# A decoder layer on one core: where its three phases begin to split weights, where a gate and two resets stand in the scan, and the order of two steps of VectorE in the experts

## The chip, the cores and the metric

The kernel runs on one core of a Trainium2 chip. Its engines run programs of their own and meet at semaphores: TensorE (PE, with its weight loads PEld), VectorE (DVE), ScalarE (ACT), GpSimd (POOL), and SyncE (SP), which issues the DMAs. The metric is the device time of one execution, in microseconds (us). Before the change it is 4578.73 (median of three runs, 4569.02 to 4586.21).

## The reference

A batch of 16 rows of 256 tokens and 512 channels goes through three sublayers, each with a residual and a layer norm behind it:

```python
x = layernorm(x + mamba(x))
x = layernorm(x + cross_attention(x, ctx, ctx, mask))
x = layernorm(x + feed_forward(x))
```

Mamba projects x to 2 x 1024 channels (`W_in`), convolves one half over 4 tokens, and runs a scan with 16 states for each of the 1024 channels:

```python
def step(h, inp):
    d_t, B_t, C_t, x_t = inp
    dA = jnp.exp(d_t[..., None] * A)
    h = dA * h + d_t[..., None] * B_t[:, None, :] * x_t[..., None]
    y = jnp.einsum('bds,bs->bd', h, C_t)
```

`y + xc * D` is multiplied by `silu(z)`, the gate, and projected by `W_out`. Cross attention has 16 heads of 32. The feed-forward part is a dense layer of 2048 plus 2048 experts, of which 8 are chosen for each of 4 heads by the sums of two top-8 lists (product keys): `silu(x . down * softmax(scores))` weighs rows of `up`.

## The kernel before, in words

The kernel is three functions, one for each sublayer, which run one after the other with a barrier between: `mamba_phase`, `cross_phase`, `expert_phase`. In each, every engine has a block with a prologue and a loop over the 16 rows (`steps`; the rows between the first and last two stand in a hardware loop of two rows a turn).

**Split weights.** Products with float32 weights and inputs are made of float16 parts. ACT writes the high part (a scaled copy), DVE the low part (`value * scale - high`), and `split_product` (L36, its matmuls have line L40) multiplies the parts. So a tile goes DMA, ACT, DVE, PE.

**mamba_phase.** SP loads x of row 0, the four chunks of `w_in` (a semaphore each, `win_loaded`; they are staged in the tile `h`), then seven smaller weights and `w_out`; these eight count up `w_loaded`. x of the next row goes into the same tile `x_stage` when DVE has made the low part of the one before. In the prologue ACT (from L371) and DVE (from L484) first wait for all eight of `w_loaded`, do what the small weights need (`a_neg`, `conv_w`, the eight `skip` tiles L561), and split then: x (ACT L412, DVE L556), `w_in` (ACT L444, DVE L566). PE waits for `w_loaded`, `set_up` and `y_skip` ahead of its first product. The groups of the first row follow (`first_groups`): PE `win`, ACT `empty` (L382), DVE `convolve` (L497).

In the loop a row has 32 units (256 tokens, four states and 128 channels each). ACT makes `decay` (L437), POOL the input `h = u * b` (L621), DVE the scan (L545). Then `h` is multiplied by C: by DVE (L552), or by POOL (L630) in the units whose number modulo 8 is 1, 4 or 6. PE sums over the states into `y_acc` (L328). POOL runs three units behind with its product, PE four behind. Between the units DVE does other steps, by a table of unit numbers in `step`: the gate (L514) in units 15, 20, 30 and 5 of the next row; in unit 13 the low part of x for the row after the next (`low_x`, L556); `reset` (L508, it waits for POOL's `make_u`, L641) in units 6 and 14, and 26 and 30 for the next row.

**cross_phase.** SP loads ctx, the weights k, v, q and o (`stage_loaded`, staged in `w_stage`), x, and the biases; x, the biases and the mask count up `w_loaded`. ACT and DVE wait for `w_loaded` ahead of everything, then split ctx and the four weights (ACT L977, L1015; DVE L1086); PE waits for `w_loaded`, all four low parts and `set_up`. The first group is k, which ACT takes out of PSUM with its bias (L989).

**expert_phase.** In the prologue ACT splits `w_query` (L1637), then empties x's transposes; DVE makes both low parts of x (L1848), then that of `w_query` (L1868). A row has eight slots. The order of PE is a list (`plan`): in slot j the masks 2j+1 (`reach_ps`, L1520), the transposes `wt` of the experts' weights of slot j-2 (L1506), the dense product `down`, in slots 3 and 7 the transposes `reach` (L1489), masks 2j+2 and `up`, in slots 0 to 2 groups for the next row (`xt`, `q`, `sim`), the product `dot` of x with the experts' down rows, and `experts` of slot j-2. The groups xt, q, sim, reach and wt share one PSUM bank, `turn_ps`: each waits until the one before it in the list has been emptied (`bank_freed`).

For `wt` that is by ACT (L1613, the high part) and then DVE's `low_w` (L1861). DVE's slot is

```python
keep_half(b, p, s, 0); low_hid(b, s); keep_half(b, p, s, 1)
low_w(b, s - 2)          # of the row before in slots 0 and 1
weigh_quarter(b, p, s)   # act_w * dot, L1806; in slots 3 and 7 first tail, L1802
```

(here in one line each), and then, in slot 2 from the second row on, `add_stats` (L1815 to L1821), and in every slot a part of `choose`: the top-8 lists and the one-hot tiles for the half row to come (L1683 to L1775). `keep_half` (L1788) compares PE's masks. After `weigh_quarter` ACT takes silu (L1625) and POOL adds the heads (`add_heads`, L1952 and L1957) and makes the products of the exponentials (`ex`, L1942).

## Time and profile before

| | |
|---|---|
| median of three runs | 4578.73 us |
| profiled execution | 4568.72 us |
| its span (first to last instruction) | 4566.9 us |
| busy in the span | PE 90%, DVE 86%, POOL 71%, ACT 52% |
| mean granted clock of TensorE | 0.968 |
| instructions | 71571 |

The span is what the engines' rows cover; the execution's own time is 1.8 us more. The busy shares are means over three phases with different limits: the mamba phase goes to about 2006 us, the cross phase to about 2800, the experts to the end. An engine's idle time counts only where the work that ends last waits for it; so the rows below are of single phases.

### The profile page before, as it was taken

Reading aid. Unit: us, or ns where it says so; the run is one execution under the profiler, and the core shown is the slowest. Engines: PE = TensorE matmul, PEld = TensorE weight load, DVE = VectorE, ACT = ScalarE, POOL = GpSimd, SP = SyncE. Lnnn points to the kernel's source line nnn. Section 1 sums busy time; section 2 is a strip of 40 time slices with the busy share of each in tenths; the row PEclk is TensorE's granted clock in tenths of the full one; section 3 lists DMA queues with packets and bytes.
Section 4 is the critical chain, followed back from the end, with each engine's and each line's share of the span. In section 5 each row is a group of like instructions: output and inputs, shape, how many; then the busy total and the mean of one; then the engine's idle time right before and its main releaser. Section 6 shows DMA issues by size and latency. Waiting matters only on the chain. (4 is left out here: it accounts for less than half of the span.)

```text
span 4566.9 us, 71571 instructions
## 1 busy us (share of the span) xinstructions
PE 4093.4 (90%) x24960; PEld 2777.1 (61%) x24960; DVE 3916.6 (86%) x5620; ACT 2375.8 (52%) x4702; POOL 3249.5 (71%) x1560
## 2 busy tenths in 40 slices
PE   4898889999889888859999995999999999999998
PEld 3666667666666666636666663555555555555554
DVE  4999999999999999947777776889898989898996
ACT  4666666666666666626555553334343434343443
POOL 2999999999999999933334343666666666666665
PEclk8999999999999999979999997999999999999999
DMA  3111111111111111122222224223222322232222
GB/s 109 47 49 41 50 44 49 43 47 50 52 43 51 52 52 47 47 79 84 75 103 83 106 77 155 93 88 102 89 97 89 98 91 97 89 100 93 97 90 73
DMA packets 96642, 344.46 MB, mean 75 GB/s; under 512 B 10051, under 2 KB 10819, under 8 KB 95045
## 3 DMA queue, kind: packets, MB, share of 16 engines
q1 hardware_dynamic: 96324, 340.16, 21.7%
q8 instruction: 208, 3.41, 0.3%
q14 instruction: 110, 0.89, 0.1%
HBM read 297.66 MB, written 42.47 MB: 74 GB/s over the span
## 5 line engine op out<-in xcount | busy, mean ns | idle before, releaser
L621 POOL TENSOR_TENSOR h<-u,b_all 128x1024 f32<-128x1024 f32 x512 | 1195.7, 2359 | 12.5 <-PE y_acc L328 12.5
L437 ACT ACTIVATE decay<-delta,a_neg 128x256 f32<-128x256 f32 x2048 | 853.2, 463 | 651.1 <-DVE h L552 522.2
L328 PE MATMUL y_acc<-h,ident 128*128 128x256 f32 x4096 | 989.3, 393 | 127.1 <-POOL h L630 86.5
L328 PEld LDWEIGHTS y_acc<-h,ident 128*128 128x128 f32 x4096 | 786.4, 196 | 291.6 <-POOL h L630 100.6
L545 DVE TENSOR_TENSOR_SCAN decay<-decay,h 128x1024 f32<-128x1024 f32 x320 | 730.9, 2284 | 26.1 <-ACT decay L437 26.1
L1952 POOL TENSOR_TENSOR act_w<-act_w 128x1024 f32<-128x1024 f32 x128 | 315.6, 2466 | 500.4 <-ACT act_w L1625 500.4
L1189 POOL TENSOR_TENSOR e<-e,inv 128x1024 f32<-128x1024 f32 x128 | 242.3, 1893 | 488.2 <-DVE inv L1069 488.2
L630 POOL TENSOR_TENSOR h<-h,c_all 128x1024 f32<-128x1024 f32 x192 | 464.9, 2421 | 80.6 <-DVE h L545 80.6
L40 PE MATMUL front<-x_t,w_in 128*128 128x256 f16 x3072 | 382.3, 285 | 108.6 <-DVE conv L497 63.2
L1942 POOL TENSOR_TENSOR ex<-exp_xy 128x2048 f32<-128x2048 f32 x128 | 466.5, 3644 | 1.2 <-issue 1.2
L545 DVE TENSOR_TENSOR_SCAN h<-decay,h 128x1024 f32<-128x1024 f32 x192 | 438.2, 2282 | 31.7 <-ACT decay L437 30.8
L1788 DVE SCALAR_TENSOR_TENSOR act_w<-reach_ps,ex 128x512 f32<-128x512 f32 x512 | 328.7, 683 | 144.4 <-PE reach_ps L1520 122.5
L40 PEld LDWEIGHTS front<-x_t,w_in 128*128 128x128 f16 x3072 | 310.8, 102 | 183.4 <-DVE conv L497 74.7
L552 DVE TENSOR_TENSOR h<-decay,c_all 128x1024 f32<-128x1024 f32 x320 | 391.8, 1224 | 14.4
L1625 ACT ACTIVATE act_w<-act_w 128x2048 f32<-128x2048 f32 x128 | 244.7, 1912 | 278.8 <-DVE act_w L1806 278.7
L40 PE MATMUL out_ps<-w_ffn,hid_parts 128*128 128x512 f16 x1536 | 356.9, 383 | 0.0
L40 PE MATMUL up_ps<-f_x_t,w_ffn 128*128 128x256 f16 x3072 | 356.3, 272 | 0.0
L40 PE MATMUL out_ps<-up_e,w_exp 128*128 128x512 f16 x1536 | 352.5, 379 | 3.4 <-DVE w_exp L1861 3.4
L1006 ACT ACTIVATE e<-score_ps,shift,scale_b 128x256 f32<-128x256 f32 x512 | 283.7, 564 | 137.1 <-DVE shift L1064 137.1
L40 PE MATMUL dot_ps<-down_t,f_x_t 128*128 128x512 f16 x1536 | 352.5, 379 | 0.0
L1613 ACT ACTIVATE w_exp<-f_turn_ps 128x512 f16<-128x512 f32 x128 | 76.1, 595 | 494.5 <-PE f_turn_ps L1506 494.5
L40 PEld LDWEIGHTS up_ps<-f_x_t,w_ffn 128*128 128x128 f16 x3072 | 298.5, 98 | 55.6
(190 smaller groups left out, 6904.5 us busy)
## 6 DMA issues: line engine op xcount, KB each, us to landing
w_ffn<-w_late_parts SPq DMA_DIRECT2D x128, 1024.0 KB, 5.0
b_all<-bc SPq DMA_DIRECT2D x64, 512.0 KB, 3.8
c_all<-bc SPq DMA_DIRECT2D x64, 512.0 KB, 4.6
piece<-in_w_late SPq DMA_DIRECT2D x32, 512.0 KB, 4.4
w_late_parts<-piece_parts SPq DMA_DIRECT2D x32, 512.0 KB, 3.0
x_stage<-in_x_t SPq DMA_DIRECT2D x16, 512.0 KB, 5.6
x_tok<-in_x_tok SPq DMA_DIRECT2D x16, 512.0 KB, 3.4
x<-x_tok SPq DMA_DIRECT2D x16, 512.0 KB, 2.7
```

Source lines behind the costliest of these rows:

```text
L40: mm = nc.tensor.matmul(out, lhs(a, c), rhs(b, c), start=(start and c == 0 and n == 0), stop=(stop and c == chunks - 1 and n == 2), skip_g ...
L328: mm = nc.tensor.matmul(y_acc[m // 2 % 2][:, m % 2, :], ident[:], h[:, h_slot(p, unit), s, :], start=False, stop=(unit % 8 == 7 and s == H ...
L437: last = nc.scalar.activation(decay[unit % NDECAY][:, s, :], delta[:, p, m, :], ACT.Exp, scale=a_neg[:, m, s0 + s:s0 + s + 1])
L545: nc.vector.tensor_tensor_scan(flat_h if on_pool(unit) else flat, flat, flat_h, 0.0, ALU.mult, ALU.add).then_inc(scan_done, 1)
L552: nc.vector.tensor_tensor(hu, a[:], c_all[:, s0:s0 + HS, :], ALU.mult).then_inc(hc_ready, 1)
L621: nc.gpsimd.tensor_tensor(h[:, h_slot(p, unit)], ub, b_all[:, s0:s0 + HS, :], ALU.mult).then_inc(bu_ready, 1)
L630: nc.gpsimd.tensor_tensor(hu, hu, c_all[:, s0:s0 + HS, :], ALU.mult).then_inc(ph_ready, 1)
L1006: ins = nc.scalar.activation(e[:, u % 4, n, :], score_ps[u % 2][:, n, :], ACT.Exp, bias=shift[:, p, u, n:n + 1], scale=scale_b[:, p, 0, qt ...
L1625: nc.scalar.activation(act_w[:, i % 2], act_w[:, i % 2], ACT.Silu).then_inc(silu_ready, 1)
L1788: ins = nc.vector.scalar_tensor_tensor(out=act_w[:, i % 2, hh].rearrange("p x y -> p (x y)"), in0=reach_ps[k][:], scalar=TOP + 0.5, in1=ex ...
L1942: nc.gpsimd.tensor_tensor(ex[:, i % 2], exp_xy[:, t, :, q * QX:(q + 1) * QX].unsqueeze(3).to_broadcast([P, PH, QX, NK]), exp_xy[:, t, :, X ...
L1952: nc.gpsimd.tensor_tensor(w[:, 0:2], w[:, 0:2], w[:, 2:4], ALU.add).then_inc(half_ready, 1)
```

## The change

It has five parts.

1. The prologue of `mamba_phase`: ACT and DVE split x and `w_in` first and wait for `w_loaded` behind that; `a_neg`, `conv_w`, the `skip` tiles and the second row's x come after the splits. PE's waits for `w_loaded`, `set_up` and `y_skip` move from its start to the first `xdbl` group.
2. DVE's loop in `mamba_phase`: the first gate of a row goes from unit 15 to 13, ahead of `low_x`; the next row's resets from units 26 and 30 to 28 and 31.
3. The prologue of `cross_phase`: ACT and DVE wait for `w_loaded` behind the splits, and PE's groups of the first row wait only for the weight that they use.
4. The prologue of `expert_phase`: the first `xt` is emptied ahead of the split of `w_query`, and the low part of `w_query` stands between the two low parts of x.
5. DVE's loop in `expert_phase`: `weigh_quarter` stands ahead of `low_w`.

```diff
@@ mamba, PE
-            pe.wait_ge(w_loaded, 16 * 8)
             pe.wait_ge(w_lo, KD)
-            pe.wait_ge(set_up, N_SET_UP)
-            pe.wait_ge(y_skip, MI)
...
+                if kind == "xdbl":
+                    pe.wait_ge(w_loaded, 16 * 8)
+                    pe.wait_ge(set_up, N_SET_UP)
+                    pe.wait_ge(y_skip, MI)
                 make(kind, b, b % 2, i, front[bank])
@@ mamba, ACT
-            act.wait_ge(w_loaded, 16 * 8)
-            nc.scalar.activation(a_neg[:], a_neg[:], ACT.Exp).then_inc(a_ready, 1)
-            act.wait_ge(a_ready, 2)
-            act.wait_ge(set_up, N_SET_UP)
...
+            act.wait_ge(w_loaded, 16 * 8)
+            nc.scalar.activation(a_neg[:], a_neg[:], ACT.Exp).then_inc(a_ready, 1)
             high_x(1, 1)
+            act.wait_ge(conv_step, 1)
             for kind, b, i, bank in first_groups:
...
+            act.wait_ge(a_ready, 2)
             for unit in range(2):
                 decays(0, 0, unit)
@@ mamba, DVE
             low_x(0, 0)
-            low_x(1, 1)
             for c in range(KD):
                 dve.wait_ge(w_hi, c + 1)
...
+            dve.wait_ge(w_loaded, 16 * 8)
+            nc.vector.tensor_scalar(conv_w[:], conv_w[:], UNSCALE, None, ALU.mult).then_inc(conv_step, 1)
...
+            for m in range(MI):
+                nc.vector.tensor_scalar(skip[:, m, :], ident[:], d_skip[:, m:m + 1], None, ALU.mult).then_inc(y_skip, 1)
+            low_x(1, 1)
...
-                    if unit in (15, 20, 30):
-                        gate(b, p, {15: 0, 20: 1, 30: 2}[unit])
+                    if unit in (13, 20, 30):
+                        gate(b, p, {13: 0, 20: 1, 30: 2}[unit])
                     if unit == 13 and ahead(b, 2):
                         low_x(b + 2, p)
...
-                    if unit in (26, 30) and ahead(b, 1):
-                        reset(b + 1, 1 - p, (unit - 26) // 4)
+                    if unit in (28, 31) and ahead(b, 1):
+                        reset(b + 1, 1 - p, (unit - 28) // 3)
@@ cross, PE
-            pe.wait_ge(w_loaded, 16 * 5)
-            pe.wait_ge(split_lo, len(weights))
-            pe.wait_ge(set_up, 3)
...
+                if is_zero(b):
+                    pe.wait_ge(*{"xt": (set_up, 3), "k": (split_lo, 1), "v": (split_lo, 2), "q": (split_lo, 3),
+                                 "o": (split_lo, 4)}[kind])
@@ cross, ACT
-            act.wait_ge(w_loaded, 16 * 5)
...
                 nc.scalar.activation(w[:, 0], w_stage[:, n], ACT.Copy, scale=W_SCALE).then_inc(split_hi, 1)
+            act.wait_ge(w_loaded, 16 * 5)
@@ cross, DVE
-            dve.wait_ge(w_loaded, 16 * 5)
...
                 low_part(split_hi, n + 1, w[:, 1], w_stage[:, n], w[:, 0], split_lo, W_SCALE)
+            dve.wait_ge(w_loaded, 16 * 5)
@@ experts, ACT
-            act.wait_ge(w_staged, 16)
...
                 if kind in ("xt", "q", "sim", "up", "reach"):
                     empty(kind, 0, 0, i)
+                if (kind, i) == ("xt", 0):
+                    act.wait_ge(w_staged, 16)
...
@@ experts, DVE
-            for i in range(TT):
-                low_x(0, 0, i)
+            low_x(0, 0, 0)
             dve.wait_ge(stage_hi, 1)
...
+            low_x(0, 0, 1)
...
                     keep_half(b, p, s, 1)
+                    weigh_quarter(b, p, s)
                     if s >= 2:
                         low_w(b, s - 2)
                     elif not first:
                         low_w(b - 1, QS + s - 2)
-                    weigh_quarter(b, p, s)
```

How the instructions stand on the engines, at the three places of which the prediction speaks:

DVE at the start of `mamba_phase`, before (a_neg, conv_w, skip, then the low parts of x and of w_in, staged in h):

```order
L485 TENSOR_SCALAR a_neg<-a_neg 128x128 [waits a_ready]
L487 TENSOR_SCALAR conv_w<-conv_w 128x32 [waits w_loaded]
L561 TENSOR_SCALAR skip<-ident,d_skip 128x128 [waits set_up,conv_step]
L561 TENSOR_SCALAR skip<-ident,d_skip 128x128 x7
L556 SCALAR_TENSOR_TENSOR x_t<-x_stage,x_t 128x1024 [waits x_hi] x2
L566 SCALAR_TENSOR_TENSOR w_in<-h,w_in 128x2048 [waits w_hi] x4
L497 SCALAR_TENSOR_TENSOR conv<-front,conv_w,conv 128x253 [waits conv_first]
```

and with the change:

```order
L549 SCALAR_TENSOR_TENSOR x_t<-x_stage,x_t 128x1024 [waits x_hi]
L555 SCALAR_TENSOR_TENSOR w_in<-h,w_in 128x2048 [waits w_hi] x4
L558 TENSOR_SCALAR conv_w<-conv_w 128x32 [waits w_loaded]
L561 TENSOR_SCALAR a_neg<-a_neg 128x128 [waits a_ready,conv_step]
L565 TENSOR_SCALAR skip<-ident,d_skip 128x128 [waits set_up]
L565 TENSOR_SCALAR skip<-ident,d_skip 128x128 x7
L549 SCALAR_TENSOR_TENSOR x_t<-x_stage,x_t 128x1024 [waits x_hi]
L490 SCALAR_TENSOR_TENSOR conv<-front,conv_w,conv 128x253 [waits conv_first]
```

The low parts of x and `w_in` stand first and wait for ACT's high parts alone; the wait for `w_loaded` stands behind them.

DVE in the mamba loop, units 12 to 15 of a row, before (the scan is printed as the SCALAR_TENSOR_TENSOR of decay and h, the low part of x as x_t, the gate as xc):

```order
L545 SCALAR_TENSOR_TENSOR h<-decay,h 128x1024 [waits bu_ready,decay_ready]
L556 SCALAR_TENSOR_TENSOR x_t<-x_stage,x_t 128x1024 [waits x_hi]
L545 SCALAR_TENSOR_TENSOR decay<-decay,h 128x1024 [waits bu_ready,decay_ready]
L552 TENSOR_TENSOR h<-decay,c_all 128x1024 [waits scan_done]
L508 MEMSET delta 128x2 [waits u_ready]
L545 SCALAR_TENSOR_TENSOR h<-decay,h 128x1024 [waits bu_ready,decay_ready]
L514 TENSOR_TENSOR xc<-y_acc,z_silu 128x512 [waits z_ready,y_mm]
L545 SCALAR_TENSOR_TENSOR decay<-decay,h 128x1024 [waits bu_ready,decay_ready]
L552 TENSOR_TENSOR h<-decay,c_all 128x1024 [waits scan_done]
```

and with the change:

```order
L538 SCALAR_TENSOR_TENSOR h<-decay,h 128x1024 [waits bu_ready,decay_ready]
L507 TENSOR_TENSOR xc<-y_acc,z_silu 128x512 [waits z_ready,y_mm]
L549 SCALAR_TENSOR_TENSOR x_t<-x_stage,x_t 128x1024 [waits x_hi]
L538 SCALAR_TENSOR_TENSOR decay<-decay,h 128x1024 [waits bu_ready,decay_ready]
L545 TENSOR_TENSOR h<-decay,c_all 128x1024 [waits scan_done]
L501 MEMSET delta 128x2 [waits u_ready]
L538 SCALAR_TENSOR_TENSOR h<-decay,h 128x1024 [waits bu_ready,decay_ready]
L538 SCALAR_TENSOR_TENSOR decay<-decay,h 128x1024 [waits bu_ready,decay_ready]
L545 TENSOR_TENSOR h<-decay,c_all 128x1024 [waits scan_done]
L538 SCALAR_TENSOR_TENSOR decay<-decay,h 128x1024 [waits bu_ready,decay_ready]
```

The gate went from behind the scan of unit 14 to behind that of unit 12, and ahead of the low part of x, which has the scan of unit 13 behind it.

DVE in slot 7 of the experts, before (low_w, tail, weigh_quarter and the first of choose):

```order
L1788 SCALAR_TENSOR_TENSOR act_w<-reach_ps,ex 128x512 [waits mask_made]
L1788 SCALAR_TENSOR_TENSOR act_w<-reach_ps,ex 128x512
L1861 SCALAR_TENSOR_TENSOR w_exp<-f_turn_ps,w_exp 128x512 [waits f_w_hi]
L1802 TENSOR_TENSOR tail_w<-tail_w,dot_ps 128x256 [waits f_dot_made]
L1806 TENSOR_TENSOR act_w<-act_w,dot_ps 128x2048 [waits p_ready]
L1683 MEMSET kept 128x32 [waits f_sim_emptied]
L1686 MAX best<-sim 128x8 x8
```

with the change:

```order
L1786 SCALAR_TENSOR_TENSOR act_w<-reach_ps,ex 128x512 [waits mask_made]
L1786 SCALAR_TENSOR_TENSOR act_w<-reach_ps,ex 128x512
L1800 TENSOR_TENSOR tail_w<-tail_w,dot_ps 128x256 [waits f_dot_made]
L1804 TENSOR_TENSOR act_w<-act_w,dot_ps 128x2048 [waits p_ready]
L1859 SCALAR_TENSOR_TENSOR w_exp<-f_turn_ps,w_exp 128x512 [waits f_w_hi]
L1681 MEMSET kept 128x32 [waits f_sim_emptied]
L1684 MAX best<-sim 128x8 x8
```

and PE in the same slot, before (wt, down, reach, up; with the change its rows are the same but for the line numbers):

```order
L1506 MATMUL f_turn_ps<-f_ident,w_tok 128x128 [waits w_ready,f_wt_emptied]
L1506 MATMUL f_turn_ps<-f_ident,w_tok 128x128 x3
L40 MATMUL out_ps<-w_ffn,hid_parts 128x512 [waits f_hid_lo]
L40 MATMUL out_ps<-w_ffn,hid_parts 128x512 x11
L1489 MATMUL f_turn_ps<-f_ident_b,reach 96x128 [waits hot_ready,f_wt_emptied]
L1489 MATMUL f_turn_ps<-f_ident_b,reach 96x128 x3
L40 MATMUL up_ps<-f_x_t,w_ffn 128x256 [waits ffn_loaded0,f_xt_emptied,f_hid_lo]
L40 MATMUL up_ps<-f_x_t,w_ffn 128x256 x23
```

`low_w`, which counts up `f_wt_emptied`, went behind the tail and the product with the dots; PE's reach waits for `f_wt_emptied`, and only `down` stands between it and the transposes whose bank it waits for.

## Rows read from the trace of the kernel before

**Rows 1.** Windows of mamba and experts: start:end us, then busy us (x instructions) per engine.

```profile
190.00:1975.00 1785.00, 1591.87 (x7748) 1210.28 (x7747) 1680.83 (x1397) 1158.41 (x2391) 1703.20 (x784) 0.96 0.14 49
2900.00:4430.00 1530.00, 1474.11 (x8919) 877.24 (x8918) 1371.68 (x2757) 610.94 (x774) 1019.76 (x485) 1.00 0.28 94
```

**Rows 2.** Timeline, start of mamba: start, us, engine line op out<-in [idle before <-releaser].

```profile
20.27 0.31 ACT L371 ACTIVATE a_neg<-a_neg 128x128 f32<-128x128 f32 x1 [18.24 <-DMA w_out<-in_w_out]
...
40.24 6.01 PE L40 MATMUL front<-x_t,w_in 128*128 128x256 f16 x42 [40.24 <-DVE w_in L566]
```

**Rows 3.** Tile h, where w_in is staged: duration ns min/median/max, first and last start; landing.

```profile
L218 SPq DMA_DIRECT2D h<-in_w_in x4: 424/436/557, 1.2 to 2.7; - x4
...
DMA to landing us min/median/max: 5.8/8.8/11.7
```

**Rows 4.** Timeline, start of cross, ACT.

```profile
2022.54 1.06 ACT L977 ACTIVATE ctx_parts<-ctx_t 128x1024 f16<-128x1024 f32 x1 [19.44 <-DMA b_o<-in_b_o]
...
2037.18 0.47 ACT L989 ACTIVATE k_t<-misc,b_k 128x256 f32<-128x256 f32 x1 [6.38 <-PE misc L40]
```

**Rows 5.** Tile w_stage, the four weights of cross.

```profile
DMA to landing us min/median/max: 5.6/8.7/11.7
```

**Rows 6.** Timeline, start of the experts.

```profile
2806.06 1.91 ACT L1637 ACTIVATE w_query<-ex 128x2048 f16<-128x2048 f32 x1 [20.12 <-DMA ex<-in_w_query]
...
2811.62 2.28 DVE L1868 SCALAR_TENSOR_TENSOR w_query<-ex,w_query 128x2048 f16<-128x2048 f32 x1
...
2814.01 4.66 PE L40 MATMUL f_turn_ps<-f_x_t,w_query 128*128 128x256 f16 x24 [3.66 <-DVE w_query L1868]
```

**Rows 7.** Timeline, mamba, row 8 of the batch, units 12 to 16, DVE and POOL.

```profile
1093.91 1.20 DVE L556 SCALAR_TENSOR_TENSOR x_t<-x_stage,x_t 128x1024 f16<-128x1024 f32 x1
1094.07 3.25 POOL L630 TENSOR_TENSOR h<-h,c_all 128x1024 f32<-128x1024 f32 x1 [0.22 <-DVE h L545]
...
1096.46 2.30 DVE L545 TENSOR_TENSOR_SCAN decay<-decay,h 128x1024 f32<-128x1024 f32 x1 [1.35 <-ACT decay L437]
...
1102.14 0.67 DVE L514 TENSOR_TENSOR xc<-y_acc,z_silu 128x512 f32<-128x512 f32 x1
```

**Rows 8.** Timeline, mamba, row 0 of the batch, the same place.

```profile
137.78 7.15 DVE L556 SCALAR_TENSOR_TENSOR x_t<-x_stage,x_t 128x1024 f16<-128x1024 f32 x1
...
142.58 1.27 POOL L641 TENSOR_TENSOR u<-delta,xc 128x512 f32<-128x512 f32 x1
```

**Rows 9.** Timeline, experts, slot 7, DVE and PE.

```profile
3375.18 0.68 DVE L1861 SCALAR_TENSOR_TENSOR w_exp<-f_turn_ps,w_exp 128x512 f16<-128x512 f32 x1
...
3376.11 2.28 DVE L1806 TENSOR_TENSOR act_w<-act_w,dot_ps 128x2048 f32<-128x2048 f32 x1
...
3376.80 0.39 PE L1489 MATMUL f_turn_ps<-f_ident_b,reach 128*96 128x128 bf16 x4
```

**Rows 10.** Timeline, experts, slot 2 of the next row, DVE, POOL and PE.

```profile
3418.53 2.28 DVE L1806 TENSOR_TENSOR act_w<-act_w,dot_ps 128x2048 f32<-128x2048 f32 x1
...
3422.27 0.69 DVE L1749 TENSOR_TENSOR hot_x<-iota,at_f 128x512 f32<-128x512 f32 x1
...
3422.82 2.35 POOL L1952 TENSOR_TENSOR act_w<-act_w 128x1024 f32<-128x1024 f32 x1 [1.99 <-ACT act_w L1625]
3422.99 2.73 DVE L1753 TENSOR_TENSOR hot_x<-hot_x,counts 128x512 f32<-128x512 f32 x1
...
3427.48 0.41 DVE L1775 TENSOR_TENSOR tail_w<-tail_w,beyond 128x256 f32<-128x256 f32 x1
3427.59 3.78 POOL L1942 TENSOR_TENSOR ex<-exp_xy 128x2048 f32<-128x2048 f32 x1
...
3429.57 0.60 PE L1520 MATMUL reach_ps<-spread,reach_t 96*128 96x512 bf16 x2
```

**Rows 11.** Waits of PE in the experts' window: total us, times, longest us.

```profile
PE reach_ps L1520 <- DVE act_w L1788: 46.5, 34, 2.0
...
PE f_turn_ps L1467 <- DVE f_x_t L1848: 3.8, 12, 0.3
```

More of the change, by code:

```diff
@@ L483, in _ @@
         def _(dve):
-            dve.wait_ge(a_ready, 1)
-            nc.vector.tensor_scalar(a_neg[:], a_neg[:], -1.0, -1.0e-27, ALU.mult, ALU.min).then_inc(a_ready, 1)
-            dve.wait_ge(w_loaded, 16 * 8)
-            nc.vector.tensor_scalar(conv_w[:], conv_w[:], UNSCALE, None, ALU.mult).then_inc(conv_step, 1)
-            dve.wait_ge(conv_step, 1)
-            dve.wait_ge(set_up, N_SET_UP)
             def convolve(b, i, bank):
@@ L557, in low_x @@
                                                op0=ALU.mult, op1=ALU.subtract).then_inc(x_lo, 1)
-            for m in range(MI):
-                nc.vector.tensor_scalar(skip[:, m, :], ident[:], d_skip[:, m:m + 1], None, ALU.mult).then_inc(y_skip, 1)
             low_x(0, 0)
-            low_x(1, 1)
             for c in range(KD):
@@ L567, in _ @@
                                                op0=ALU.mult, op1=ALU.subtract).then_inc(w_lo, 1)
+            dve.wait_ge(w_loaded, 16 * 8)
+            nc.vector.tensor_scalar(conv_w[:], conv_w[:], UNSCALE, None, ALU.mult).then_inc(conv_step, 1)
+            dve.wait_ge(conv_step, 1)
+            dve.wait_ge(a_ready, 1)
+            nc.vector.tensor_scalar(a_neg[:], a_neg[:], -1.0, -1.0e-27, ALU.mult, ALU.min).then_inc(a_ready, 1)
+            dve.wait_ge(set_up, N_SET_UP)
+            for m in range(MI):
+                nc.vector.tensor_scalar(skip[:, m, :], ident[:], d_skip[:, m:m + 1], None, ALU.mult).then_inc(y_skip, 1)
+            low_x(1, 1)
             for i in range(4):
@@ L1048, in _ @@
         def _(dve):
-            dve.wait_ge(w_loaded, 16 * 5)
-            nc.vector.tensor_scalar(scale[:], mask[:], 0, float(HD) ** -0.5, ALU.not_equal, ALU.mult).then_inc(scale_ready, 1)
-            dve.wait_ge(scale_ready, 1)
             def scales(b, p):
@@ L1125, in _ @@
                 low_part(split_hi, n + 1, w[:, 1], w_stage[:, n], w[:, 0], split_lo, W_SCALE)
+            dve.wait_ge(w_loaded, 16 * 5)
+            nc.vector.tensor_scalar(scale[:], mask[:], 0, float(HD) ** -0.5, ALU.not_equal, ALU.mult).then_inc(scale_ready, 1)
+            dve.wait_ge(scale_ready, 1)
             for _, kind, off, i in groups:
@@ L1634, in normalise @@
                                      scale=rstd[:, t:t + 1]).then_inc(out_ready, 1)
-            act.wait_ge(w_staged, 16)
-            nc.scalar.activation(w_query[:, 0].rearrange("p c n -> p (c n)"), ex[:, 0].rearrange("p h x y -> p (h x y)"),
-                                 ACT.Copy, scale=W_SCALE).then_inc(stage_hi, 1)
             for _, kind, _, i in first_plan:
@@ L1643, in _ @@
                     empty(kind, 0, 0, i)
+                if (kind, i) == ("xt", 0):
+                    act.wait_ge(w_staged, 16)
+                    nc.scalar.activation(w_query[:, 0].rearrange("p c n -> p (c n)"),
+                                         ex[:, 0].rearrange("p h x y -> p (h x y)"), ACT.Copy,
+                                         scale=W_SCALE).then_inc(stage_hi, 1)
             def step(b, p, first, last):
```

## The prediction

> **What bounds the kernel now.** I read the windows first, to see which engine sets the pace of each phase [rows 1]. In a stretch of the mamba phase VectorE (DVE) and GpSimd (POOL) are busy 94% and 95% of the time, PE 89%; in a stretch of the experts PE is busy 96% and DVE 90%. So a term on DVE counts in full in the first, and in the experts only what PE has to wait for counts. Then the timeline at the start of each phase, where the order of work, not an engine, is the limit [rows 2, 4, 6]; the groups by tile for how long a weight takes to land [rows 3, 5]; the timeline of DVE and POOL where the gate and the low parts move [rows 7 to 10]; and last PE's waits in the experts, which say what DVE's lead is worth there [rows 11].
>
> **The change part by part** (minus is faster). The sum is made against the profiled execution, 4568.7 us (span 4566.9 and 1.8 around it). The median of the runs shown is 4578.7, 10.0 above it; 0.5% is 22.9 us.
>
> *Start of mamba.* Before, ACT's first instruction waits 18.24 us for the last of eight weights, w_out, until 20.27, though the four chunks of w_in need none of the others; only then come the splits, and PE starts at 40.24 [rows 2]. The last chunk is issued at 2.7 and lands at most 11.7 later, so at 14.4 [rows 3]. A chunk's high part takes 1.91 on ACT and its low part 2.28 on DVE, by the rows of the same form at the start of the experts [rows 6]. After: 14.4 + 1.9 + 2.3, and PE starts near 18.8: **-21.4**. The exponential of a_neg, conv_w, the eight skip tiles and the second row's x now fall between 20.3 and some 22.5, beside PE's first products (6.01 for 42 of them [rows 2]), so this work is covered; with no such cover it would cost those 2.2 us, which I keep for the range. PE's own wait for w_loaded now stands ahead of x_dbl, long after 20.3, and costs nothing. SP and POOL issue what they issued before.
>
> *Start of cross.* ACT waits 19.44 us for the same reason, here for b_o, until 2022.54, and then splits four weights before k_t can leave PE at 2037.18 [rows 4]. Chunks land 5.6 to 11.7 us after their issue [rows 5], and the first suffices for PE's k. But ACT's bias for k_t still needs w_loaded, so k_t comes at about 2022.6: **-14.6**. All four weights are split by then but for a part of the fourth, which is not wanted yet.
>
> *Start of the experts.* ACT first splits w_query (2806.06, 1.91), and DVE's low part of it stands behind both low parts of x, at 2811.62; PE's first product is at 2814.01 [rows 6]. After, xt(0) is emptied before the split, the low part of w_query starts when its high part ends (2807.97), ends at 2810.25, low_x(1) (0.68, the form of L1861 in rows 9) behind it, and PE starts at about 2811.0: **-3.0**. The three starts together: -39.0.
>
> *Mamba's loop, the gate.* In unit 13 the scan waits 1.35 us for ACT's decays [rows 7], and a gate placed there would vanish in it; in unit 15 it costs its pitch, 0.58 of 0.67 [rows 7]. That alone would be -0.58 a row. But the low part of x, L556, which has both inputs in SBUF, is started at 1093.91, just ahead of POOL's product at 1094.07, and the two exclude each other: the product is stretched to 3.25 [rows 7]. Behind the gate, L556 comes at 1094.5, when POOL's product runs. Here the cost of the edit is not in the trace, and I bound it by two rows. Either it enters where the product of 2.35 ends: 1096.4 + 1.1, so scan 13 at 1097.5 in place of 1096.46, +1.04 - 0.58 = +0.46 a row. Or POOL's make_u (1.27 [rows 8]) goes first as well: +1.73 a row. Thirteen rows have this step: +6 and +22; the three others save 1 together. I take the first, **+5**, as a blocked operation of DVE mostly comes in at POOL's next boundary (L1753 in rows 10 does), and keep +21 for the range. The ground for the second is row 0 of the batch, where L556 took 7.15 in place of 1.20 and came in only when POOL had nothing to do [rows 8].
> The Trainium skill ("SBUF — State Buffer", section "SBUF: two separate sides") says of the pair of ports that these engines share that whichever of such two operations starts first has it for the whole instruction and the other blocks. By that rule alone a second loss in a row is luck, which is the first of the two prices; the 7.15 shows that it can come three times in a row here.
>
> *Mamba's loop, the resets.* A reset that comes later waits less for POOL, which is busy 95% [rows 1]; but what DVE wins there it waits for POOL's next input in the unit behind: 0.
>
> *Experts, slots 3 and 7.* DVE's order is now weigh_quarter (2.28), then low_w. What is late next is whoever waits for low_w. PE's plan has reach's transposes in these two slots right behind `down`, in the one bank (turn_ps) that low_w frees. Before, low_w ran at 3375.18 to 3375.86 and the transposes came at 3376.80 without a wait [rows 9]. After, tail and weigh come first, low_w starts 0.33 (tail's pitch) and 2.21 (weigh's) later, at 3377.72, and ends at 3378.46 with the handover: PE waits **1.66**. Slot 3 has the same step. Of 31 such places the five at the loop's jumps, where PE waits up to 2.0 already [rows 11], absorb it: 26 x 1.66 = **+43**. PE's lateness isn't won back from DVE's later lateness, since DVE in turn waits for PE in slots 4, 7, 0 and 1.
>
> *Experts, slots 0 to 2.* PE's waits for f_x_t, 0.3 each [rows 11], and a shorter one in slot 2 go: -0.46 a row, **-7**.
>
> *Experts, slots 4 to 6.* PE waits here for DVE's act_w, 46.5 us in 34 waits [rows 11]. DVE is late because operations of choose stand behind POOL's add_heads on the shared ports (L1753 takes 2.73 in rows 10, where 0.69 is usual). add_heads follows weigh by 4.3 and is now 0.6 earlier against choose. Slot 4 wins 0.4; in slot 5 L1749, which now starts just inside add_heads, loses more than that. I take +0.75 a row, **+12**; the bounds are -0.6 a row, if slot 5 loses nothing, and +1.0, so -10 and +16.
>
> *Experts, slot 2.* From the second row on, add_stats stands between weigh and choose. Before, L1749 starts 3.74 after weigh, POOL's L1952 4.29 after it [rows 10]. With low_w between, L1749 starts 4.34 after weigh: 0.05 behind POOL, not 0.55 ahead of it. It then waits for L1952's 2.35, L1753 for what follows, and L1775, which now starts 0.11 before POOL's L1942 (3427.48 against 3427.59), comes after it. L1942 takes 3.78 with L1775 ahead of it, and would end near 3431. keep_half's 1.2 follow, with 0.4 of L1775, and PE's masks, now at 3429.57 [rows 10], wait until about 3432.6: 3.1 in 15 rows, **+47**. If L1749 gets in first, the price is nothing; between these ends I take the first, by the 0.05.
>
> The sum: -39.0 + 5 + 43 - 7 + 12 + 47 = **+61**. On the profiled execution that is 4630, on the median, which is what runs will be compared by, **4640**.
>
> **The rivals.**
> 1. *L1749 gets in first.* The margin in slot 2 is 0.05 us, and which engine has the ports is seen only by who is stretched. Then the 47 don't come: +14, 4593, or with low_x behind make_u +30, 4609. For it: the narrow margin. Against it: the distance of L1749 to L1952 is the same within 0.02 in all 15 rows, so the order should fall the same way each time, and what the change adds to it, a low part's pitch of 0.60, is larger than the 0.55.
> 2. *Faster: choose slips past add_heads.* The place is slots 4 to 6. If add_heads, 0.6 earlier, is over or begun early enough that the blocked operations pass in a better order, DVE regains up to 2.0 a slot (2.73 - 0.69), and PE's waits for act_w go. They are 46.5 in 1530 us, so 54 in the phase of 1767. With half of them gone in place of my +12, and no stall in slot 2, it is -39 + 5 + 43 - 7 - 27 = -25, 4554; with all gone -52, 4527. As the other four terms leave +2, it decides from 25 of the 54 on. Against it: slot 5's first operation falls inside add_heads, not behind it.
> 3. *The low part of x starves in every row as in row 0* [rows 8]: 7.15 - 1.20 on top of the 0.46, so 6.4 a row in 13 rows, +83 in place of +5: +139, 4718. Against it: this was seen in one row only, at the beginning, where POOL had three products in hand.
> 4. *The starts give less than they say*: another wait stands where w_loaded stood. That takes from the 39 no more than the 14.6 of cross, and leaves the sign as it is; it is in the range.
>
> **How the numbers follow.** The stall of slot 2 comes: 0.55, of which 0.37 with the lower price of low_x (4640) and 0.18 with the higher one (4656). It doesn't come: 0.27, of which 0.20 at 4593 (no change that can be told) and 0.07 at 4609 or, with the bounds of slots 4 to 6, above 4602. Faster by rival 2: 0.12. Starved: 0.06. So slower by over 0.5%: 0.55 + 0.07 + 0.06 = 0.68; within 0.5%: 0.20; faster: 0.12. The range leaves out rivals 2 and 3, 0.18: its low end is 4593 with slots 4 to 6 at their lower bound (-10 in place of +12), 4571; its high end 4656 with these at +16 and the 2.2 of the start, 4662.
>
> **What would show it.** In the profile after: PE's first matmul near 18.8, k_t near 2022.6, the first product of the experts some 3 us sooner after that phase begins. PE's waits in the experts: a new line, reach's transposes behind DVE's w_exp, 1.66 each in 26 places. In slot 2 L1775 starting after L1942 and the masks waiting about 3.1; if L1775 still comes just before L1942, rival 1 is right. In mamba L556 longer than 1.20 in most rows, and the period of a row up by 0.5. The prediction is wrong altogether if reach's transposes don't wait, or if PE's waits for act_w shrink by more than the new ones take.

## The result and the profile after

The changed kernel is slower: 4645.86 us, median of 4 runs (4634.51 to 4661.74), against 4575.3 for the kernel before (median of 4). The ratio is 1.0165, 95% interval 1.0133 to 1.0197, or +70.6 us, where +61 was forecast.

The two profiled executions, 4568.72 and 4661.74, are 93.0 apart; of this some 18 are accident, as shown further down. First the phases, before, as windows from one phase's first DMA to the next's (start:end, length, then busy us and instructions of PE, PEld, DVE, ACT and POOL, PE's granted clock, DMA share, GB/s):

```profile
0.00:2006.20 2006.20, 1726.77 (x8448) 1309.52 (x8448) 1812.29 (x1534) 1261.09 (x2568) 1809.79 (x842) 0.96 0.14 50
2006.20:2800.10 793.90, 709.47 (x6528) 483.30 (x6528) 563.48 (x1013) 429.47 (x1268) 290.57 (x164) 0.96 0.26 91
2800.10:4567.00 1766.90, 1657.16 (x9984) 984.31 (x9984) 1540.80 (x3073) 685.29 (x866) 1149.12 (x555) 0.99 0.29 97
```

and after:

```profile
0.00:1991.50 1991.50, 1726.29 (x8448) 1311.00 (x8448) 1833.12 (x1534) 1265.21 (x2568) 1812.42 (x841) 0.95 0.15 51
1991.50:2790.50 799.00, 714.71 (x6528) 487.26 (x6528) 564.00 (x1013) 431.34 (x1268) 290.86 (x165) 0.95 0.26 91
2790.50:4660.00 1869.50, 1686.75 (x9984) 988.55 (x9984) 1597.49 (x3073) 684.28 (x866) 1158.56 (x555) 0.97 0.27 91
```

Mamba became 14.7 shorter, cross 5.1 longer, the experts 102.6 longer. In the experts PE executes the same 9984 instructions, but is busy 29.6 longer, at a lower clock (0.97 against 0.99). So PE's waits grew by 73.0 there, and slower products cost the other 29.6. Some 20 of these are the clock's: twelve more stretches at half the clock than before, each worth 1.7 (last section). The rest no row assigns.

The three starts, in the timeline of the changed kernel: PE's first product and `a_neg` in mamba [rows 2],

```profile
18.78 7.00 PE L40 MATMUL front<-x_t,w_in 128*128 128x256 f16 x48 [18.78 <-DVE w_in L555]
20.26 0.31 ACT L442 ACTIVATE a_neg<-a_neg 128x128 f32<-128x128 f32 x1 [3.86 <-DMA w_out<-in_w_out]
```

`k_t` in cross [rows 4],

```profile
2008.74 0.48 ACT L986 ACTIVATE k_t<-misc,b_k 128x256 f32<-128x256 f32 x1 [1.81 <-DMA b_o<-in_b_o]
```

and the first product with `w_query` in the experts [rows 6]:

```profile
2801.69 4.64 PE L40 MATMUL f_turn_ps<-f_x_t,w_query 128*128 128x256 f16 x21 [3.98 <-DVE f_x_t L1846]
```

PE starts at 18.78 in place of 40.24, and the wait for w_out at 20.26 stands behind that. `k_t` comes 17.2 after its phase's start (1991.5) in place of 31.0, and what it waits for is b_o, no longer PE. The experts' first product comes 11.2 after the phase's start in place of 13.9. That is -21.5, -13.8 and -2.7.

The gate's place, DVE and POOL in the same view, units 13 and 14 of row 8 of the batch [rows 7]:

```profile
1075.33 0.67 DVE L507 TENSOR_TENSOR xc<-y_acc,z_silu 128x512 f32<-128x512 f32 x1
1075.49 2.36 POOL L629 TENSOR_TENSOR h<-h,c_all 128x1024 f32<-128x1024 f32 x1
1075.91 3.02 DVE L549 SCALAR_TENSOR_TENSOR x_t<-x_stage,x_t 128x1024 f16<-128x1024 f32 x1
...
1077.80 2.26 POOL L640 TENSOR_TENSOR u<-delta,xc 128x512 f32<-128x512 f32 x1
...
1078.86 2.28 DVE L538 TENSOR_TENSOR_SCAN decay<-decay,h 128x1024 f32<-128x1024 f32 x1
```

The gate (L507) is free, but `low_x` (L549) comes 0.4 behind the start of POOL's product (L629), takes 3.02 in place of 1.20, and comes in where this product ends: then POOL's next (L640) is the one that is stretched. The scan starts at 1078.86 and waits for nothing any more: the wait of 1.35 for ACT that it had has been used up.

PE's waits in the experts' loop (total us, times, longest us):

```profile
PE reach_ps L1516 <- DVE act_w L1786: 100.9, 48, 6.0
PE f_turn_ps L1485 <- DVE w_exp L1859: 38.4, 25, 1.6
```

The second line is new. The first was 60.4 in 40 before, by the same view. Where it grew is seen in slot 2 [rows 10], with the reach of slot 3 as the last row:

```profile
3439.07 2.29 DVE L1804 TENSOR_TENSOR act_w<-act_w,dot_ps 128x2048 f32<-128x2048 f32 x1
...
3443.38 2.35 POOL L1950 TENSOR_TENSOR act_w<-act_w 128x1024 f32<-128x1024 f32 x1 [1.72 <-ACT act_w L1621]
3443.42 2.86 DVE L1747 TENSOR_TENSOR hot_x<-iota,at_f 128x512 f32<-128x512 f32 x1
...
3446.31 1.64 DVE L1751 TENSOR_TENSOR hot_x<-hot_x,counts 128x512 f32<-128x512 f32 x1
...
3448.59 3.62 POOL L1940 TENSOR_TENSOR ex<-exp_xy 128x2048 f32<-128x2048 f32 x1
3449.71 2.78 DVE L1773 TENSOR_TENSOR tail_w<-tail_w,beyond 128x256 f32<-128x256 f32 x1
...
3453.75 0.60 PE L1516 MATMUL reach_ps<-spread,reach_t 96*128 96x512 bf16 x2 [3.07 <-DVE act_w L1786]
...
3458.94 0.42 PE L1485 MATMUL f_turn_ps<-f_ident_b,reach 128*96 128x128 bf16 x4 [1.56 <-DVE w_exp L1859]
```

L1747 starts 0.04 us behind POOL's L1950, where it was 0.55 ahead: it takes 2.86 in place of 0.69. All that follows on DVE is late, until L1773, which comes behind the start of POOL's L1940 and takes 2.78. PE's masks wait 3.07. Five microseconds later the transposes of reach wait 1.56 for `low_w`.

This is so in rows 2 to 13 of the batch, those of the hardware loop. In rows 1, 14 and 15, which stand outside it, L1747 starts the same 0.04 behind POOL's L1950, and yet it goes first. In row 14:

```profile
4471.76 2.92 POOL L1950 TENSOR_TENSOR act_w<-act_w 128x1024 f32<-128x1024 f32 x1 [1.72 <-ACT act_w L1621]
4471.80 0.66 DVE L1747 TENSOR_TENSOR hot_x<-iota,at_f 128x512 f32<-128x512 f32 x1
4472.49 2.73 DVE L1751 TENSOR_TENSOR hot_x<-hot_x,counts 128x512 f32<-128x512 f32 x1
...
4476.98 0.42 DVE L1773 TENSOR_TENSOR tail_w<-tail_w,beyond 128x256 f32<-128x256 f32 x1
...
4478.90 0.60 PE L1516 MATMUL reach_ps<-spread,reach_t 96*128 96x512 bf16 x2
```

L1747 takes 0.66, POOL's L1950 is stretched to 2.92 in its place, and the masks don't wait. So the stall comes in 12 rows of 15, and recorded starts that are 0.04 apart don't tell which engine goes first. Why the rows outside the loop differ is open.

### The profile page after: what moved, and what is told of

It reads as the page before. It is cut to its first block and busy times, and to the rows that moved or that the text cites. A ratio compares the mean times of both kernels' runs of the same rounds, so it can differ in the third digit from the quotient of the medians.

```text
span 4659.9 us, 71573 instructions
## 1 busy us (share of the span) xinstructions
PE 4127.8 (89%) x24960; PEld 2786.8 (60%) x24960; DVE 3994.6 (86%) x5620; ACT 2380.8 (51%) x4702; POOL 3261.8 (70%) x1560
## 5 line engine op out<-in xcount | busy, mean ns | idle before, releaser
L1950 POOL TENSOR_TENSOR act_w<-act_w 128x1024 f32<-128x1024 f32 x128 | 312.6, 2442 | 552.0 <-ACT act_w L1621 552.0
L629 POOL TENSOR_TENSOR h<-h,c_all 128x1024 f32<-128x1024 f32 x192 | 453.3, 2361 | 83.3 <-DVE h L538 82.4
L1940 POOL TENSOR_TENSOR ex<-exp_xy 128x2048 f32<-128x2048 f32 x128 | 464.6, 3630 | 1.2 <-issue 1.2
L40 PE MATMUL out_ps<-w_ffn,hid_parts 128*128 128x512 f16 x1536 | 379.7, 400 | 0.0
```

The lines of the kernel that those rows point to most:

```text
L40: mm = nc.tensor.matmul(out, lhs(a, c), rhs(b, c), start=(start and c == 0 and n == 0), stop=(stop and c == chunks - 1 and n == 2), skip_g ...
L629: nc.gpsimd.tensor_tensor(hu, hu, c_all[:, s0:s0 + HS, :], ALU.mult).then_inc(ph_ready, 1)
L1940: nc.gpsimd.tensor_tensor(ex[:, i % 2], exp_xy[:, t, :, q * QX:(q + 1) * QX].unsqueeze(3).to_broadcast([P, PH, QX, NK]), exp_xy[:, t, :, X ...
L1950: nc.gpsimd.tensor_tensor(w[:, 0:2], w[:, 0:2], w[:, 2:4], ALU.add).then_inc(half_ready, 1)
```

## The experiments

Row times are the distances between the same instruction (layer norm statistics) of one row and the next, in the profiled execution; phase lengths are as in the windows above. The medians of the kernel before were 4571.66 (18 runs) on the chip of the first four, 4575.24 (11 runs) on that of the last four; on that of the four between them it has one run, 4565.88. The kernels whose time is given with one run are compared by their rows and phases, since single times scatter by more than most of these differences. At the jumps of the hardware loop, every second row, the experts' rows are longer (108.2 to 109.4 in the kernel before); where one row time is given, it is that of the rows between.

**The three starts alone.** All edits of the changed kernel but those in the two loops:

```diff
-                    if unit in (13, 20, 30):
-                        gate(b, p, {13: 0, 20: 1, 30: 2}[unit])
+                    if unit in (15, 20, 30):
+                        gate(b, p, {15: 0, 20: 1, 30: 2}[unit])
...
-                    weigh_quarter(b, p, s)
                     if s >= 2:
                         low_w(b, s - 2)
                     elif not first:
                         low_w(b - 1, QS + s - 2)
+                    weigh_quarter(b, p, s)
```

> The kernel before with the three new starts alone. Theory (the starts win what the timeline says): the time falls by 39, of which 21 in mamba, 15 in cross, 3 in the experts; PE's first matmul at 18.8; row periods as before (118.97 in mamba, 106.14 in the experts). Rival (the cross phase gives its 14.6 back, as the changed kernel's profiled execution seems to: its cross phase was 5 longer, with five waits of 5.4 at the turn of the loop where before had two): the cross phase is again 794 or longer and the time falls by 20 to 25 only.

Measured: 4529.45 (9 runs), ratio 0.9917 (0.9887 to 0.9948), -42. The first row of mamba reaches its statistics at 228.4 in place of 249.5, and the rows are 118.98 and 106.15. The rival falls: the cross phase was 773.8 long, 20 shorter than before, and 6 of these are accident.

**The order in the experts alone**, on the kernel before:

```diff
                     keep_half(b, p, s, 1)
+                    weigh_quarter(b, p, s)
                     if s >= 2:
...
-                    weigh_quarter(b, p, s)
```

> The kernel before with weigh_quarter ahead of low_w alone. Theory: the experts' phase grows by 100 (7.2 a row: 3.1 at the masks of slot 2, twice 1.6 at reach, about 0.9 in slots 5 and 6), mamba and cross stay as they were, and the time grows by 95 to 105, ratio 1.021 to 1.023. Rival (part of the 7.2 a row comes with the other edits, for instance by another phase between POOL and DVE): under 5 a row, under 75 in all.

Measured: 4674.5 (4 runs), ratio 1.0237 (1.0188 to 1.0286), +103. The experts' phase was 1871.9, 105 longer. So this one edit explains the loss: 103, less 42 for the starts, and 6 for the gate make 67.

**The changed kernel with the old order in the experts** (the same lines, the other way round):

> The changed kernel with low_w ahead of weigh_quarter again, all else as changed. Theory: the experts' rows are back at 106.1, the time is that of before less 39 and plus 6 for the gate: -33, ratio 0.993. Rival (the other edits move the experts too): rows longer than 106.5, ratio above 0.997.

Measured: 4537.03 (10 runs), ratio 0.9934 (0.9905 to 0.9962), -35; rows of 106.16 in the experts, 119.45 in mamba.

**The gate and the resets alone**, on the kernel before:

```diff
-                    if unit in (15, 20, 30):
-                        gate(b, p, {15: 0, 20: 1, 30: 2}[unit])
+                    if unit in (13, 20, 30):
+                        gate(b, p, {13: 0, 20: 1, 30: 2}[unit])
...
-                    if unit in (26, 30) and ahead(b, 1):
-                        reset(b + 1, 1 - p, (unit - 26) // 4)
+                    if unit in (28, 31) and ahead(b, 1):
+                        reset(b + 1, 1 - p, (unit - 28) // 3)
```

> The kernel before with the gate in unit 13 ahead of low_x and the resets in units 28 and 31, nothing else. Theory (low_x comes behind the start of POOL's product and enters where that ends): L556's successor waits about 1 us longer in rows 1 to 13, the period is 119.4 in place of 118.97, the mamba phase 6 longer. Rival (it enters only behind make_u): 120.6, phase 20 longer. Rival (the resets cost the 0.4, not the gate): low_x is not lengthened.

Measured: 4584.92 (one run); rows of 119.36, +0.4 each, the phase 6.4 longer; `low_x` in the view by tile (ns, minimum, median, maximum), all 13 lengthened:

```profile
L556 DVE SCALAR_TENSOR_TENSOR x_t<-x_stage,x_t x13: 3012/3019/3115, 261.3 to 1693.8; 128x1024 f16<-128x1024 f32 x13
```

**The gate behind `low_x`**, resets as changed:

```diff
                     if unit == 13 and ahead(b, 2):
                         low_x(b + 2, p)
+                    if unit in (13, 20, 30):
+                        gate(b, p, {13: 0, 20: 1, 30: 2}[unit])
```

> The kernel before with the gate in unit 13 behind low_x, resets as in the change. Theory (the gate itself falls into the scan's wait of 1.35, and only its place ahead of low_x made it cost): low_x takes 1.2, the period is 118.4, the mamba phase 8 shorter than before. Rival (the scan's wait comes again one unit later, since ACT's decays or POOL are late): 118.9 or more. Rival (the resets cost): above 119.1.

Measured: 4556.59 (one run); 118.38 a row, 0.6 less than before and 1.0 less than with the gate ahead, and

```profile
L556 DVE SCALAR_TENSOR_TENSOR x_t<-x_stage,x_t x13: 1199/1200/1520, 265.9 to 1686.5; 128x1024 f16<-128x1024 f32 x13
```

The first theory holds for the rows: the gate costs nothing in unit 13, its place ahead of `low_x` costs 1.0. The phase was only 1.4 shorter than before, not 8: its first row came 4.9 later. (The execution with the order in the experts alone, whose mamba code is that of before, had its first row 3.4 later too, so the first row isn't the edit's.) In row 0 `low_x` took 7.18 once more.

**Old order in slots 3 and 7 only**, in the changed kernel:

```diff
+                    if s in (0, 1, 2, 4, 5, 6):
                         weigh_quarter(b, p, s)
                     if s >= 2:
...
+                    if s not in (0, 1, 2, 4, 5, 6):
+                        weigh_quarter(b, p, s)
```

> The changed kernel with low_w ahead of weigh_quarter in slots 3 and 7 alone. Theory (reach waits for low_w, and this wait is on the path): no wait of reach's transposes behind w_exp; a row of the experts is 3.1 shorter, 110.2 in place of 113.3, and the masks of slot 2 still wait 3.1. Rival (the wait is made up for elsewhere, since PE waits for act_w anyway): rows stay above 112.5.

Measured: 4637.03 (one run); no wait at reach any more, but rows of 113.1 and 115.3 in turn, nearly the 113.3 and 115.4 of the changed kernel, as the rival says. The phase, 15.0 shorter than there, as a window:

```profile
2780.80:4635.20 1854.40, 1702.01 (x9984) 1001.59 (x9984) 1596.48 (x3073) 685.50 (x866) 1156.87 (x555) 0.96 0.27 92
```

PE is busy 1702.0, 15.3 more than in the changed kernel and 44.9 more than before, with the same 9984 instructions, at 0.96; and its waits for act_w are 110.2 by the same view, 9.3 more. Of the 38.4 at reach this leaves some 14. What happens to the clock is seen behind the masks of slot 2:

```profile
3436.41 1.03 PE L1516 MATMUL reach_ps<-spread,reach_t 96*128 96x512 bf16 x2 [3.06 <-DVE act_w L1786]
3437.24 1.06 PE L1502 MATMUL f_turn_ps<-f_ident,w_tok 128*128 128x128 f32 x4
3438.09 5.02 PE L40 MATMUL out_ps<-w_ffn,hid_parts 128*128 128x512 f16 x12
```

After the wait of 3.06 the twelve products of `down` take 5.02, which take 2.75 at the full clock, and the two groups ahead of them 1.03 and 1.06 in place of 0.60: some 3.1 in this row, which is what the two waits at reach are worth. (It is the longest such stretch of the loop; the others are worth 1.7 each.) So the theory's term was neither shown nor refuted here; slots 3 and 7 in the new order by themselves, below, settle it.

**Old order in slot 2 only** (as above, with 2 in place of 3 and 7):

> The changed kernel with low_w ahead of weigh_quarter in slot 2 alone. Theory (the 0.6 that add_stats comes later against POOL makes the stall): the first one-hot product of slot 2 takes 0.7 again, the last product of choose 0.4, the masks don't wait, and a row is 3.1 shorter, 110.2. Rival (the stall comes from the order in the slots ahead, 0 and 1): the row stays at 113.3.

Measured: 4600.85 (one run); rows of 110.0 to 112.2, the phase 1831.0, 38.5 shorter than the changed kernel's. The wait of 3.07 is gone. PE's waits:

```profile
PE reach_ps L1516 <- DVE act_w L1786: 64.5, 37, 6.0
PE f_turn_ps L1485 <- DVE w_exp L1859: 47.8, 31, 1.6
```

Against the changed kernel the waits for act_w are 36.4 less, which is about 12 times 3.07; those at reach are 9.4 more; and PE is busy 11.6 less (1675.2). These three make up the 38.5.

**`add_stats` behind choose in slot 2**, the new order everywhere:

```diff
-                    if s == 2 and not first:
-                        add_stats(b - 1, 1 - p, 1)
                     if s < 3:
                         choose(s + 1, b, p, 1, s == 0 and not last)
...
+                    if s == 2 and not first:
+                        add_stats(b - 1, 1 - p, 1)
```

> The changed kernel with add_stats of slot 2 behind choose and not ahead of it; the low part stays behind weigh everywhere. Theory (only the order of arrival at the shared ports, 0.05 apart, decides): the one-hot product starts 1.5 ahead of POOL's sum of heads and takes 0.7, the last product of choose is over before POOL's exponentials, the masks don't wait, 110.2 a row. Rival (slot 2 is late because low_w, 0.6, is late, whatever the ports do): the masks still wait over 1.5, rows above 111.7.

Measured: 4615.46 (one run); rows of 110.0 to 112.2, the phase 1830.2. Slot 2:

```profile
3420.52 2.29 DVE L1804 TENSOR_TENSOR act_w<-act_w,dot_ps 128x2048 f32<-128x2048 f32 x1
...
3423.32 0.68 DVE L1747 TENSOR_TENSOR hot_x<-iota,at_f 128x512 f32<-128x512 f32 x1
3424.04 0.69 DVE L1751 TENSOR_TENSOR hot_x<-hot_x,counts 128x512 f32<-128x512 f32 x1
...
3424.83 2.36 POOL L1950 TENSOR_TENSOR act_w<-act_w 128x1024 f32<-128x1024 f32 x1 [1.73 <-ACT act_w L1621]
...
3426.49 0.97 DVE L1773 TENSOR_TENSOR tail_w<-tail_w,beyond 128x256 f32<-128x256 f32 x1
...
3431.97 0.60 PE L1516 MATMUL reach_ps<-spread,reach_t 96*128 96x512 bf16 x2
```

L1747 now comes 1.5 ahead of POOL's L1950 and takes 0.68; L1773 is over before L1940 begins; the masks don't wait. DVE does the same work as in the changed kernel, with `low_w` as late. The order of arrival is the cause, not the lateness of `low_w` by itself.

**The new order in slots 3 and 7 only**, on the kernel before (`if s in (3, 7)`):

> The kernel before with weigh_quarter ahead of low_w in slots 3 and 7 alone. Theory (the wait of reach for low_w is 1.6 and on the path): 1.6 at reach in 26 to 29 places, no stall in slot 2, waits for act_w as before or less by what PE is late; a row 109.3 in place of 106.14, the experts' phase 40 to 50 longer. Rival (what the run with slots 3 and 7 in the old order seemed to say, whose rows stayed at 113.1: the wait is made up for elsewhere): rows under 107.5. That run's rows are explained by the clock if here PE's clock falls rarely and the row still grows by 3.

Measured: 4630.57 (one run); rows of 109.75, the phase 1812.0, 45.1 longer:

```profile
PE reach_ps L1520 <- DVE act_w L1788: 51.5, 37, 6.0
PE f_turn_ps L1489 <- DVE w_exp L1861: 47.8, 31, 1.6
```

```profile
2816.70:4628.70 1812.00, 1661.04 (x9984) 980.89 (x9984) 1543.98 (x3073) 682.37 (x866) 1149.77 (x555) 0.99 0.28 94
```

PE's busy time, 1661.0, is 3.9 above that of before, and its clock 0.99, so no gain or loss is hidden in the clock. The wait is on the path. The 31 waits are 1.54 each in the mean; those at the loop's jumps, which I had left out, are there too, and in their place the waits for act_w fell from 60.4 to 51.5. The rival of the run with slots 3 and 7 in the old order falls with this; there the clock took what reach gave back.

**The new order in slots 4 to 6 only**, on the kernel before:

> The kernel before with weigh_quarter ahead of low_w in slots 4 to 6 alone. Theory (in slot 5 the one-hot products now meet POOL's sum of heads): PE's waits for act_w in slots 5 and 6 are 0.7 and 2.7 in place of 0.97 and 1.59, +0.9 a row, and where PE's clock falls behind the 2.7 another 1.7 in some rows; 107.0 to 107.9 a row, the phase 14 to 28 longer. Rival (what slot 4 wins outweighs it): 106.1 or less.

Measured: 4589.32 (one run); rows of 107.1 and 108.7, at the loop's jumps up to 112.1, the phase 1798.0, 31.1 longer, which is more than the 14 to 28 expected:

```profile
2789.50:4587.50 1798.00, 1674.22 (x9984) 989.92 (x9984) 1544.00 (x3073) 685.42 (x866) 1154.41 (x555) 0.98 0.28 95
```

PE is busy 17.1 longer than before, and waits 14.0 longer: PE's waits for act_w are 74.0 (60.4 before). In slots 5 and 6 they are 0.73 and 2.74 (0.97 and 1.59 before). The size of the wait was as expected, and the clock doubled its price.

**The best of it.** The three starts, the gate behind `low_x`, the resets and the experts as before:

> The same without the edit in slots 0 and 1: the three starts and the gate behind low_x, the experts' loop as before. Theory: -42 - 8 = -50, ratio 0.989; rows 118.37 in mamba and 106.14 in the experts. Rival (the gate's gain is only of the period and given back at the phase's ends): ratio as with the starts alone, 0.9917.

Measured: 4524.84 (6 runs), ratio 0.9881 (0.9852 to 0.991), -50. The rows are 118.40 and 106.16. Against the starts alone (0.9887 to 0.9948, measured on another chip) the intervals overlap, so the gate's part is shown by its rows and not by the time. With the resets moved, and the gate behind `low_x` as here, the rows were 118.38: the place of the resets changes nothing, as forecast.

The same with the new order in slots 0 and 1 (`if s in (0, 1)`):

> The kernel before with the three new starts, the gate in unit 13 behind low_x (resets as before), and weigh_quarter ahead of low_w in slots 0 and 1 alone. Theory: -42 from the starts, -8 from the gate (118.37 a row), -5 from PE's waits for f_x_t (0.32 a row): -55, ratio 0.988. Rival (slot 1's choose meets POOL and PE then waits for it): rows of the experts above 106.2, ratio above 0.990.

Measured: 4524.09 (6 runs), ratio 0.9895 (0.9861 to 0.9928), -51. Most rows of the experts are 105.60, 0.56 shorter, but every second one, at the loop's jump, is longer by up to 1.1, and in each of the five of these inside the loop PE has a stretch at half the clock (two of the five without the edit); the phase is 2.4 shorter (1763.7 against 1766.1), and no difference in time can be told; -55 was expected. Both beat the kernel before by about 50 and the changed one by about 120.

## Why the prediction was right, and where it was not

- *The sign and the size.* +61 was forecast and +70.6 measured, with the stall in slot 2 as the case that decides. Of the rivals, the first came true in part: L1747 (L1749 before) lost in 12 of the 15 rows, with the order that the 0.60 against the 0.55 said, but went first in three at the same distance of 0.04. The ground given against it, that the same distance should fall the same way each time, does not hold. The others fall: choose did not slip past add_heads, as PE's waits for act_w grew from 60.4 to 74.0 with slots 4 to 6 alone (rival 2); `low_x` starved in row 0 only (rival 3); the starts gave what they promised (rival 4).
- *The starts*: -39.0 forecast, -21.5 - 13.8 - 2.7 = -38.0 in the profile, -42 in the time of the kernel with them alone.
- *The gate*: +0.46 a row forecast, by the end of POOL's product; measured +0.4 (119.38 against 118.97). The other bound, behind make_u, was not seen in any of these rows. The rule of the Trainium skill ("SBUF — State Buffer", section "SBUF: two separate sides") that the first to start holds the shared ports for its whole instruction agrees with all 13 rows of 3.0, where POOL's product starts 0.3 to 0.4 ahead, and with 12 rows of slot 2. In the other three rows of slot 2 the product that starts 0.04 later by the trace went first, so at this distance the recorded starts don't decide; the 7.18 in row 0 (5.32 with the gate ahead) stands beside it here as before.
- *Slots 3 and 7*: +43 forecast, 45.1 by itself. The five absorbed places came out otherwise than I had it (they wait at reach, and less for act_w), which leaves the same sum.
- *Slot 2*: +47 forecast, as 3.1 in 15 rows. The 3.07 at the masks is as worked out, but it came in 12 rows, which makes 36.8 of waits; with it 9.4 less is waited at reach (47.8 against 38.4 us in the rows of waits), and PE's products are 11.6 slower. The phase is 38.5 longer for it. This was measured by undoing it only, with the other slots in the new order.
- *Slots 0 to 2*: -7 forecast. Slots 0 and 1 alone took 2.4 from the phase: 0.56 from most rows, and at the loop's jumps the slower products gave part of it back.
- *Slots 4 to 6*: +12 forecast; PE's waits alone made 14.0, within the bound of 16, the phase 31.1.
- **What was missing in the sum is PE's clock.** Every term was worked out as a wait that shifts PE's work by its own length. The steps that were mis-sized by this are slots 4 to 6 (31 for 12) and the experts as a whole: 73.0 of waits and 29.6 of slower products, of which some 20 are the clock's, where the forecast was 92 with the third start. That the sum came close is in part luck: the waits were fewer than forecast, as slot 2 stalled in 12 rows and overlapped with reach, and the slower products made up for it; one error covers the other.
- *The cross phase* was 5.1 longer in the profile, not 14.6 shorter, without any fault in the argument on its start: see the last section.

## What to carry to other kernels

An instruction of VectorE with both inputs in SBUF costs what it arrives next to: write down for each by how much it precedes or follows GpSimd's, and ask of an edit whether it changes that order; 0.6 us more ahead of one made 3 us, and moving another step away took them back. Where the two come as close as 0.04 us, count on either order. A step that frees a bank must be looked up by who waits for that bank in the fewest instructions, not by who uses its result. Price a new wait of TensorE with the slower products behind it, and measure such a term by itself, since undoing one wait may only bring out another.

## What the runs showed of the hardware that was not expected

**The clock behind a wait.** Waits of 2.0 to 3.1 of PE were followed, in some rows and not in others, by products at half the clock (1.2 GHz in place of 2.4): `down` took 5.02 or 4.44 in place of 2.75. Counted by windows of 2 us, the experts' loop had 2 such stretches before, 14 in the changed kernel and 26 in the one without the waits at reach, worth 1.7 us each (one of the 26 some 3); and none in the kernel with 31 waits of 1.54. The Trainium skill ("TensorE: Matmul & The Clock Gate", section "HAM oscillation — how this bites in real kernels") tells of a kernel in which waits of about 3 to 5 us between groups of products let the clock fall back each time. The trace agrees that it falls behind waits, here of 2.0 to 3.1, but not each time: behind the 3.07 shown in the section on the result `down` took 2.75. What decides it in a row, no run here shows.

**The loop's jump.** In some rows of the cross phase PE stands still at the start of a row and waits for nothing that the profile shows, in the changed kernel for instance:

```profile
2209.73 2.08 PE L903 MATMUL score_ps<-k_t,q_t 32*128 32x256 f32 x8 [5.43 <-issue]
2211.74 2.74 PE L40 MATMUL misc<-a_x_t,w_q 128*128 128x256 f16 x12
```

The products behind are slow as well (2.74, where 1.48 is usual), and such a row is some 6 longer (50.5 to 52.1 us against 44 to 46). There were five in the profile of the changed kernel, two in that of the kernel before, and 0, 0, 0, 3 and 4 in five kernels whose cross phase is that of the kernel before: so their number is of the execution, not of the edit. 3 x 6 is the 18 by which the profiled pair is too far apart. The DMA queue for instructions carries nine packets more for each one: 235 (packets, MB, share) with five,

```profile
q8 instruction: 235, 3.85, 0.3%
```

190 with none, in the kernel with the order in the experts alone,

```profile
q8 instruction: 190, 3.11, 0.3%
```

and 199, 208, 217 and 226 in those with one to four. The Trainium skill ("Runtime: NRT & Kernel Launch", section "Instruction fetch mechanics") says that a taken branch to a page that isn't held makes the engine fetch it before it goes on. The nine packets for each stall agree; what decides in which execution and row the page is missing, no run here shows. It is also the likely ground, argued and not shown, for the scatter of the runs of one kernel (4556 to 4599 for the kernel before).
